# A new order of the same operations on four engines, and 23 filling matmuls in place of 11

### What is the reference?

```python
mod = (silu(c) @ wmod).reshape(16, 6, 1, 256)
sa, ca, ga, sb, cb, gb = (mod[:, i] for i in range(6))
ga, gb = sign(ga) * max(|ga|, 0.25), sign(gb) * max(|gb|, 0.25)
h = layernorm(x) * (1 + ca) + sa                     # x: (16, 256, 256)
q_sem, q_geo = h @ Wq_sem, rope(h @ Wq_geo)          # 16 heads, 32 + 32
k_sem, k_geo, v = h @ Wk_sem, rope(h @ Wk_geo), h @ Wv   # 4 heads
# keys and values: positions 0..127 as the means of two blocks of 64, positions 128..255 as they are
probs = softmax(where(k_pos <= pos, exp(logit_scale) * (q_sem k_sem + q_geo k_geo) / sqrt(32), -1e9))
x = x + ga * ((probs @ v) @ Wo)
h = layernorm(x) * (1 + cb) + sb
p, idx = top_k(softmax(h @ w_router), 4)             # 128 experts
basis = silu(h @ w_gate) * (h @ w_up)                # (T, 8, 128)
mixed = sum over the 4 experts of weight * (mix[idx] @ basis)
out = mixed @ w_down + (silu(h @ shared_w_gate) * (h @ shared_w_up)) @ shared_w_down
x = x + gb * out
```

### What does the change do?

The same operations are issued in a new order on TensorE, ScalarE, VectorE and GpSimd. Ahead of `modulation_attention` on TensorE stand 17 filling matmuls in place of 11; three more stand behind it, and three ahead of `project_kv(2)`: 23 in all. On GpSimd `low_wo(1)` moves ahead of `pooled_value_copies(0)`, `low_gu(1)` moves behind `normalise(0, 1)`, and `rows_127` behind `normalise(0, 0)`. `values(0, 0)` gets a further wait, for all exponentials of the first entry. The orders behind the places shown change in the same manner.

```diff
--- before.py
+++ after.py
@@ -430,22 +430,22 @@
             inverse_std(1)
             scale_queries(1)
             low_wo(0)
+            low_gu(0)
             turned_queries(0)
             pooled_value_columns()
-            low_gu(0)
+            low_wo(1)
             pooled_value_copies(0)
-            rows_127()
             even_rows()
             normalise(0, 0)
-            low_gu(1)
+            rows_127()
             pooled_value_copies(1)
             normalise(0, 1)
             ln2(0)
+            low_gu(1)
+            ln2(1)
             low_gu(2)
-            ln2(1)
-            low_wo(1)
+            low_gu(3)
             normalise(1, 0)
-            low_gu(3)
             low_gu(4)
             ln2(2)
             normalise(1, 1)
@@ -708,6 +708,7 @@
                         pe.wait_ge(S["x_mid"], b)
                     else:
                         pe.wait_ge(S["vpj_ready"], 2)
+                        pe.wait_ge(S["exp_done"], 8)
                 pe.wait_ge(S["pT_ready"], 4 * b + 2 * t + 2)
                 for s in range(2):
                     c = DH * (2 * t + s)
@@ -815,111 +816,119 @@
                 if hi == 3:
                     ins.then_inc(S["d_out_ps"], 1)
 
-            keep_busy(11)
+            keep_busy(15)
+            keep_busy(1)
+            keep_busy(1)
             modulation_attention()
+            keep_busy(1)
+            keep_busy(1)
+            keep_busy(1)
             to_features(0)
             to_features(1)
             project_kv(0)
-            project_kv(1)
             to_features(2)
             to_features(3)
+            project_kv(1)
             pool_columns(0)
+            keep_busy(1)
+            keep_busy(1)
+            keep_busy(1)
             project_kv(2)
-            project_kv(3)
+            modulation_rows()
             project_q(0)
             pool_columns(1)
+            project_kv(3)
             pool_values()
-            modulation_rows()
+            keys_T(0)
             query_127()
             queries_T(0)
-            keys_T(0)
-            pooled_value_rows()
             turn_back()
             modulation_T()
+            pooled_value_rows()
             query_127_T()
             scores(0, 0)
             scores(0, 1)
             scores(0, 2)
+            scores(0, 3)
             score_difference()
-            scores(0, 3)
             scores(0, 4)
             project_q(1)
             scores(0, 5)
             scores(0, 6)
-            first_rows()
+            pooled_T(0, 0)
             probs_T(0, 0, 0)
             scores(0, 7)
-            pooled_T(0, 0)
+            probs_T(0, 0, 1)
+            first_rows()
             queries_T(1)
-            probs_T(0, 0, 1)
+            values(0, 0)
+            pooled_T(0, 1)
             spread_rows(0)
-            pooled_T(0, 1)
-            spread_rows(1)
             keys_T(1)
             probs_T(0, 1, 0)
-            values(0, 0)
+            spread_rows(1)
+            probs_T(0, 1, 1)
             scores(1, 0)
+            scores(1, 1)
...
@@ -1101,101 +1110,101 @@
             hidden(1)
             zero_pads()
             keys_and_values(0)
+            hidden(2)
             keys_and_values(1)
-            hidden(2)
             hidden(3)
             keys_and_values(2)
+            high_wo(0)
+            high_gu(0)
+            semantic_q(0)
+            high_wo(1)
+            modulation_rows_out()
+            high_gu(1)
             keys_and_values(3)
-            high_wo(0)
-            semantic_q(0)
-            high_gu(0)
-            modulation_rows_out()
+            split_k(0)
             rows_of_127()
             split_q(0)
-            split_k(0)
             pooled_values(0)
             pooled_values(1)
             exps(0, 0)
             exps(0, 1)
+            exps(0, 2)
             exps_127()
-            high_wo(1)
-            exps(0, 2)
             exps(0, 3)
             exps(0, 4)
...
@@ -1549,121 +1558,121 @@
             statistics(0)
             condition()
             normed(0)
-            query_scales()
             normed(1)
+            mixing()
             statistics(1)
             modulate()
+            query_scales()
             normed(2)
             block_sums(0)
-            mixing()
             normed(3)
+            block_sums(1)
             rotate_k(0)
-            block_sums(1)
+            block_sums(2)
+            tables()
             scale_queries(0)
+            block_sums(3)
             rotate_k(1)
+            pooled_hidden()
             rotate_k(2)
-            block_sums(2)
-            block_sums(3)
-            rotate_k(3)
-            pooled_hidden()
-            tables()
             rotate_q(0)
             pooled_columns()
+            rotate_k(3)
+            split_k(0)
             pooled_keys(0)
             split_q(0)
-            split_k(0)
             product_127()
             pooled_value_parts(0)
             maxima(0, 0)
             modulate_late()
             maxima(0, 1)
             maxima(0, 2)
-            minima_127()
             maxima(0, 3)
             maxima(0, 4)
-            softmax_127()
+            minima_127()
             gate_values()
             inverse_sums(0, 0)
-            pooled_value_parts(1)
+            softmax_127()
             maxima(0, 5)
             rotate_q(1)
             maxima(0, 6)
+            pooled_value_parts(1)
             turned_queries(1)
             maxima(0, 7)
             split_pooled(0, 0)
+            inverse_sums(0, 1)
+            pooled_keys(1)
             split_q(1)
-            inverse_sums(0, 1)
+            split_pooled(0, 1)
             add_first(0)
...
```

More of the change, by code:

```diff
@@ L848, in _ @@
             scores(0, 6)
-            first_rows()
+            pooled_T(0, 0)
             probs_T(0, 0, 0)
             scores(0, 7)
-            pooled_T(0, 0)
+            probs_T(0, 0, 1)
+            first_rows()
             queries_T(1)
-            probs_T(0, 0, 1)
+            values(0, 0)
+            pooled_T(0, 1)
             spread_rows(0)
-            pooled_T(0, 1)
-            spread_rows(1)
             keys_T(1)
             probs_T(0, 1, 0)
-            values(0, 0)
+            spread_rows(1)
+            probs_T(0, 1, 1)
             scores(1, 0)
+            scores(1, 1)
             f_features(0)
-            scores(1, 1)
-            probs_T(0, 1, 1)
+            values(0, 1)
             f_logits(0)
             scores(1, 2)
-            values(0, 1)
             scores(1, 3)
             f_chunk(0, 0)
+            f_chunk(0, 1)
             f_coefT(0)
-            f_chunk(0, 1)
             scores(1, 4)
-            scores(1, 5)
             f_weights(0)
@@ L876, in _ @@
             f_features(1)
+            scores(1, 5)
             scores(1, 6)
+            f_chunk(0, 2)
+            scores(1, 7)
+            pooled_T(1, 0)
+            f_chunk(0, 3)
             probs_T(1, 0, 0)
-            f_chunk(0, 2)
+            project_out(0, 1)
             f_logits(1)
-            pooled_T(1, 0)
-            project_out(0, 1)
             probs_T(1, 0, 1)
-            scores(1, 7)
-            f_chunk(0, 3)
-            values(1, 0)
             f_chunk(0, 4)
             f_chunk(1, 0)
+            f_features(2)
+            values(1, 0)
             f_coefT(1)
-            f_features(2)
+            pooled_T(1, 1)
+            f_chunk(1, 1)
             probs_T(1, 1, 0)
-            f_chunk(1, 1)
-            pooled_T(1, 1)
-            probs_T(1, 1, 1)
+            f_logits(2)
             f_weights(1)
             f_chunk(1, 2)
+            probs_T(1, 1, 1)
+            f_chunk(1, 3)
             values(1, 1)
-            f_logits(2)
+            f_inner_T(0)
             project_out(1, 0)
-            f_inner_T(0)
-            f_chunk(1, 3)
-            project_out(1, 1)
+            f_down(0)
             f_chunk(1, 4)
             f_coefT(2)
+            project_out(1, 1)
             f_chunk(2, 0)
-            f_down(0)
             f_weights(2)
             f_chunk(2, 1)
+            f_chunk(2, 2)
             f_features(3)
-            f_chunk(2, 2)
+            f_chunk(2, 3)
             f_logits(3)
             f_inner_T(1)
-            f_chunk(2, 3)
-            f_down(1)
             f_chunk(2, 4)
             f_chunk(3, 1)
+            f_down(1)
             f_coefT(3)
@@ L920, in _ @@
             f_chunk(3, 3)
+            f_inner_T(2)
             f_chunk(3, 4)
-            f_inner_T(2)
             f_chunk(3, 0)
@@ L1119, in _ @@
             exps(0, 1)
+            exps(0, 2)
             exps_127()
-            high_wo(1)
-            exps(0, 2)
             exps(0, 3)
             exps(0, 4)
+            high_gu(2)
             semantic_q(1)
             exps(0, 5)
-            high_gu(1)
             split_probs(0, 0, 0)
+            split_pooled(0, 0)
             exps(0, 6)
-            split_pooled(0, 0)
+            split_probs(0, 0, 1)
+            exps(0, 7)
+            rows_out()
```

(87 more changed lines are left out.)

### What did one profiled run look like?

One profiled execution on the slowest core, in us unless ns is written; L12 is line 12 of the kernel. 1 busy time (PEld: TensorE's weight loads), 2 busy tenths in 40 slices (PEclk: granted clock), 3 DMA queues, 4 the chain that ended last, 5 costly groups with the idle time before them and its releaser, 6 DMA issues.

```text
span 116.0 us, 1819 instructions; the slowest of 8 cores (111.6 to 116.0 us)
## 1 busy us (share of the span) xinstructions
PE 102.0 (88%) x539; PEld 73.5 (63%) x539; DVE 84.1 (72%) x265; ACT 58.9 (51%) x186; POOL 58.4 (50%) x84
## 2 busy tenths in 40 slices
PE   5929999989899982999999994999999989999880
PEld 2229655463784561649679980788599868887650
DVE  0424789898699976586948599954588994979852
ACT  4000935552999898609877883138161335332320
POOL 4023062348956999980299444599102470246220
PEclk9995589999999999558999999679999999999996
DMA  2989999999400060000000000000000001001002
GB/s 42 195 255 373 237 300 359 321 323 322 159 3 0 1 181 0 0 6 0 0 3 0 0 3 0 0 0 6 0 3 0 0 0 51 0 0 45 0 0 90
DMA packets 4013, 9.51 MB, mean 82 GB/s; under 512 B 418, under 2 KB 2082, under 8 KB 3876
## 3 DMA queue, kind: packets, MB, share of 16 engines
q1 hardware_dynamic: 4004, 9.40, 26.4%
HBM read 8.87 MB, written 0.53 MB: 81 GB/s over the span
## 4 chain that ended last, share of the span: by engine, by line
PE 60%; DVE 19%; POOL 7%; DMA 5%; issue 3%; ACT 2%; SPq 1%; DVEq 0%
PE ps L474 11%; PE ps L475 10%; PE ps L476 9%; PE ps L537 6%; DMA wmod<-in_mod 5%; PE ps L714 3%; PE ps L498 3%; DVE x L1444 3%; PE ps L718 2%; POOL wgu_l L317 2%; PE ps L690 2%; DVE wmod L1517 2%; DVE ht L1301 2%; DVE wmod L1507 2%; PE ps L752 2%
## 5 line engine op out<-in xcount | busy, mean ns | idle before, releaser
L474 PE MATMUL ps<-wgu_h,fh 128*128 128x512 f32 x40 | 17.6, 440 | 0.0
L475 PE MATMUL ps<-wgu_l,fh 128*128 128x512 f32 x40 | 16.5, 411 | 0.0
L476 PE MATMUL ps<-wgu_h,fl 128*128 128x512 f32 x40 | 16.3, 408 | 0.0
L1090 ACT ACTIVATE wmod<-ps 128x256 f32<-128x256 f32 x20 | 7.8, 391 | 13.6 <-PE ps L476 13.6
L317 POOL TENSOR_TENSOR wgu_l<-wgu_in,wgu_h 128x1024 fp32r<-128x1024 f32 x5 | 12.3, 2455 | 3.2 <-ACT wgu_h L935 3.2
L1004 ACT ACTIVATE probs<-ps,nmax 128x130 f32<-128x130 f32 x32 | 11.5, 380 | 4.1 <-DVE nmax L1416 4.1
L1507 DVE SCALAR_TENSOR_TENSOR wmod<-wmod,ps 128x256 f32<-128x256 f32 x20 | 8.2, 411 | 3.3 <-ACT wmod L1090 3.3
L1517 DVE SCALAR_TENSOR_TENSOR wmod<-wmod,w,ps 128x128 f32<-128x128 f32 x32 | 9.7, 345 | 0.6
L476 PEld LDWEIGHTS ps<-wgu_h,fl 128*128 128x128 f32 x40 | 7.9, 198 | 1.9
L474 PEld LDWEIGHTS ps<-wgu_h,fh 128*128 128x128 f32 x40 | 7.9, 197 | 1.7 <-DVE wmod L1517 0.2
L417 POOL TENSOR_TENSOR wmod<-wmod 128x256 f32<-128x256 f32 x4 | 2.9, 737 | 11.6 <-DVE wmod L1517 11.6
(11 more groups left out here) (221 smaller groups left out, 287.1 us busy)
## 6 DMA issues: line engine op xcount, KB each, us to landing
wgu_in<-in_wgu SPq DMA_DIRECT2D x5, 512.0 KB, 16.4
wq_in<-in_q SPq DMA_DIRECT2D x2, 512.0 KB, 9.9
wmod<-in_mod SPq DMA_DIRECT2D x1, 1024.0 KB, 12.7
wo<-in_wo SPq DMA_DIRECT2D x2, 512.0 KB, 14.2
x<-in_x SPq DMA_DIRECT2D x2, 256.0 KB, 5.0
wmod<-in_mod SPq DMA_DIRECT2D x1, 512.0 KB, 6.3
wkv<-in_kv SPq DMA_DIRECT2D x1, 512.0 KB, 8.1
gates<-gates_rows SPq DMA_DIRECT2D x2, 256.0 KB, 3.4
```

What stands on the lines that cost most here:

```text
L474: pe.matmul(out_, lh, rh, start=start, stop=False)
L475: pe.matmul(out_, lh, rl, start=False, stop=False)
L476: return pe.matmul(out_, ll, rh, start=False, stop=stop)
L1090: act.activation(th[slot(n)], ps[:, CHUNK_BANKS[slot(n)], 0:256], ACT.Tanh, scale=0.5).then_inc(S["th_ready"], 1)
```

### What were the times without the change?

| what | before |
|---|---|
| device time, median of 2 runs | 117.8 us (117.69 to 117.91) |
| the profiled execution | 118.12 us |
| its span on the slowest core | 116.0 us (cores 111.6 to 116.0) |
| TensorE busy | 102.0 us (88%) |
| VectorE busy | 84.1 us (72%) |
| ScalarE busy | 58.9 us (51%) |
| GpSimd busy | 58.4 us (50%) |
| TensorE's share of the chain that ended last | 60%; VectorE 19%, GpSimd 7%, DMA 5% |

### What happened to the run time?

Change in run time: +1.4%.

The changed kernel is slower: 119.1 us (median of 20) against 117.57 us (median of 19). In some executions one or two cores ran at a lower clock (125 to 130 us for this kernel); without the disturbed executions the medians are 118.8 and 117.2 us, and the ratio is 1.014, with a 95% interval of 1.011 to 1.018.

A forecast was written before the change was run, and what follows sets the result against it. The kernel was taken to wait for the modulation weights at the start, with TensorE setting the pace later. Gains of 1.5 + 2.0 + 0.5 = 4.0 us, less 0.6 us, gave 114.4 us, range 111.6 to 117.9 us.

The forecast's parts named there:

- The fillers: TensorE's start: 17 filling matmuls fill the 2.36 us idle time before the modulation, at full clock if it rises; 1.5 us counted.
- The middle: GpSimd's wgu_l subtraction moves behind normalising the second half of the first entry's probabilities; with an earlier Wo subtraction, 2.0 of 2.8 us.
- brings one for Wo forward: On GpSimd, a subtraction for Wo moves earlier into partly idle time; included in the 2.0 us gain counted there.
- the rest of the order trades small waits: All other reordering on the engines: small waits exchanged for one another, counted as nothing.
- The clock in the middle: TensorE's clock dip to 0.60 and 0.72 between 45 and 55 us should shrink with smaller gaps; 0.5 us counted.
- The strongest way to the other side: Half clock despite fillers, 1.2 us delay from three fillers, middle gain eaten: about 118.8 us; no separate chance given.
- The earlier Wo subtraction: Adverse case on GpSimd: with the first values' wait for all exponentials, it eats the middle's gain; no separate size.
- The wait of the first values for all exponentials: Adverse case at the first values: with the Wo subtraction brought forward, it eats the middle's gain; no separate size.

### Why was the prediction wrong?

The prediction was 114.4 us, with a range of 111.6 to 117.9 us and 0.63 for faster by over 2%; measured were 119.1 us. Its sum was three gains (1.5, 2.0 and 0.5 us), less 0.6 us, and no cost for the new order.

**The fillers: right.** The prediction counted 1.5 us for the start, because 17 fillers close the idle time ahead of the modulation. With the fillers alone the kernel took 115.7 us in place of 117.3 us, 1.6 us less (medians; its two lowest executions would make it 2.5 us). The modulation matmuls took 1.92 us in place of 3.16 us on core 3. They ran behind work that reached up to within 1 us of them, in place of an idle time of 2.4 us. In its Part 1 the page "TensorE: Matmul & The Clock Gate" of the Trainium skill says that throttled is the default state and that activity releases it; the two rows agree.

**The middle: right in mechanism, and smaller than counted where it was counted.** The prediction took GpSimd's subtraction for the low part of the gate and up weights out of the way of the second half of the normalisation, and counted 2.0 us. The wait of TensorE for that half (1.3 us on every core before) is gone, and from the first transposed probabilities to the first half of the values it now takes 4.4 us in place of 8.9. But on to the second half it takes 8.8 us in place of 5.5: the first rows of the output are computed later, and TensorE waits 1.5 us on every core for the normalised rows of the FFN, whose transposes stand directly ahead of the second half of the values. From the transposes to the second half the sum is 13.1 us in place of 14.1 (medians of the cores), a gain of 1.0 us. Another 1.3 us come from there to the end (58.2 us in place of 59.5), for which nothing had been counted.

**The step that failed: the new order "brings one for Wo forward, into time in which GpSimd is partly idle" (one subtraction, on GpSimd), and "the rest of the order trades small waits, and I count nothing for it".** GpSimd was idle then, but VectorE was not. On every core the subtraction held VectorE's copy of the pooled keys, which the change had moved to the same time: it took 2.5 us in place of 0.4 us, directly ahead of the low part of the queries. TensorE waited for that 1.2 to 3.2 us by core, and the first scores came 4.0 us later than before.

**The main cause of the measured outcome is this meeting of the two engines: an operation of 0.4 us held for 2.5 us, right ahead of the first scores.** With the one VectorE call for the pooled keys put back alone, the kernel took 115.7 to 116.1 us in place of 119.1 us. With only the subtraction on GpSimd moved instead, the copy took 0.34 us, the first scores started at 32.7 us in place of 35.6, and the kernel took 117.3 to 117.9 us, although the subtraction then held another operation of VectorE for 2.6 us. With the whole old order up to the first scores and the fillers kept it took 116.1 us.

The account by stages, in medians of the cores of the profiled executions: the fillers bring the first scores from 31.6 to 30.3 us, and the new order of the start takes them to 35.6 us. Of these 5.3 us the moved subtraction gives back 2.9. The rest was not isolated; in that kernel the first queries start 1.8 us later than with the fillers alone (20.3 us in place of 18.5), and ScalarE's copy of them at 25.2 us in place of 22.9. From the first scores to the end of a core the changed kernel takes 80.5 us, where the one before takes 81.9 and the one with the fillers alone 81.9 too. So the order behind the start gains, and the start costs more than that. The kernel with the old start does not show this gain (82.7 us), but in it TensorE waits 1.3 us for the Wo subtraction, which stands late again.

**The clock in the middle: right that the dip goes, wrong that none comes.** The dip at 45 to 55 us (0.66 to 0.83 by core) is gone on all cores. But seven of the eight cores have one at 30 to 40 us (0.52 to 0.94), where before all stood at 1.00. On five of them the clock falls between 33.8 and 35.7 us, in TensorE's wait for the low queries or up to 1.1 us behind it, and scores run at the lower clock, with 0.57 us for a matmul in place of 0.37 (core 7); on two it falls earlier, at about 27.8 and 30.4 us. With the subtraction moved out of the way all cores stood at 1.00 there, but seven had a dip at 40 to 50 us; with the VectorE call put back three cores kept one at 30 to 40 us. What a dip costs can be read from the cores: from the first scores to the end it is 78.9 us on the one core of the changed kernel whose clock stood at full from there to 100 us, and 80.0 to 81.4 us on the other seven; with the VectorE call put back it is 78.7 us on four cores. That is a likely reason why undoing a wait of 2.5 us gave 3 us; no run changed the clock alone.

**The strongest way to the other side** named nearly the measured time, 118.8 us, with another mechanism: a clock that stays at half in spite of the fillers. The clock did rise for the modulation on all eight cores; on three it is recorded at 0.60 to 0.84 again from 12 to 16 us. The earlier Wo subtraction was named too, but as work that eats time on GpSimd, not as one that holds VectorE. That its number is near the measured one is luck. The wait of the first values for all exponentials, named there as well, cost nothing that shows: no core has a wait of over 0.3 us at the values, and the first of them start 0.4 us earlier than before.

Two other suspects, both with waits that the trace shows, proved not to be the main cause: with the modulation rows put back alone the kernel took 118.9 us, and with the weight splits put back alone 119.1 us (there another subtraction of GpSimd held the same copy for 2.5 us). With both put back together with the pooled keys it took 118.5 us, slower than with the pooled keys alone, although its first scores start at the same 33.8 us: of the difference, 2.1 us lie behind the start of the second half of the values, where TensorE waits 1.3 us for the Wo subtraction. What makes up the rest is open.

### What carries over to other kernels?

Idle time of GpSimd is not free time: before a long GpSimd operation is moved, look at which VectorE operations fall beside it, and whether one stands in the chain; here an operation of 0.4 us became one of 2.5 us. A row whose duration is many times that of its like, and that ends with a row of another engine, is a wait that no list of waits names: look for such rows in the trace of the kernel before, where they were at hand (2.19 us for 4 elements, on core 3, and 0.16 us on four other cores). And when a reorder brings several parts, time the independent one by itself: the fillers alone made a faster kernel (115.7 us) than the whole change (119.1 us).

### What did the runs show of the hardware?

GpSimd held small VectorE operations up to the end of its own, however much of it was left: 2.51 us where both began together, 1.64 us where the copy began 0.92 us later, 1.44 us beside a GpSimd operation of 1.29 us. It was seen on a copy with cast, a tensor_scalar and operations with two inputs in SBUF (2.2 us for 4 elements on four cores of the kernel before, 0.16 us on the other four). Not held were a maximum over scores in PSUM, which kept its 0.42 us, and subtractions with one input in PSUM and one in SBUF, which kept their 0.85 and 1.29 us beside the Wo subtraction.

The 11 fillers of before took 4.0 to 4.9 us, 0.36 to 0.44 us each; the 17 took 5.4 to 6.8 us, 0.32 to 0.40 us each, and the three behind the modulation 0.27 us each on seven cores and 0.48 us on one. The modulation behind 11 fillers took 2.8 to 3.6 us on six of the eight cores and 1.9 to 2.1 us on two; behind 17 fillers it took 1.84 to 1.92 us on all eight. On two cores of the kernel before the granted clock is recorded as 1.00 from 8 to 16 us although their modulation matmuls took 3.54 us and 3.55 us, longer than the 3.16 us of core 3, which is recorded at 0.57: the duration of a known matmul is the surer sign.
